# Causal mask of the transposed attention scores: a mask matmul on TensorE in place of GpSimd's affine_select

**Profile.** The page is one execution under the profiler, slowest core; times in us unless marked ns, Lnnn a source line. Parts: engine busy times, 40 slices in busy tenths (PEclk is TensorE's granted clock), DMA queues, the critical chain, the costliest instruction groups (busy, mean ns, idle before and its releaser), DMA issues. The chain is left out here.

```text
span 1644.9 us, 26357 instructions
## 1 busy us (share of the span) xinstructions
PE 1548.2 (94%) x9242; PEld 1063.8 (65%) x9242; DVE 938.4 (57%) x1974; ACT 937.2 (57%) x2632; POOL 477.9 (29%) x725
## 2 busy tenths in 40 slices
PE   7784899999999999999999999999999999999996
PEld 5563444567776656677676656677775567687874
DVE  4454699525576675336765766256758763345332
ACT  3452367775556555766556565756555556746442
POOL 2004021324133221434133222352233213344322
PEclk9895899999999999999999999999999999999998
DMA  6444600001400000202400100123200000020000
GB/s 203 192 178 163 180 6 2 1 1 55 113 27 14 20 23 1 87 10 67 111 5 17 38 1 4 39 72 96 69 5 33 19 4 5 12 79 4 4 7 10
DMA packets 52079, 81.23 MB, mean 49 GB/s; under 512 B 8579, under 2 KB 45560, under 8 KB 49136
## 3 DMA queue, kind: packets, MB, share of 16 engines
q1 hardware_dynamic: 51952, 79.60, 15.0%
HBM read 33.53 MB, written 20.55 MB: 33 GB/s over the span
## 5 line engine op out<-in xcount | busy, mean ns | idle before, releaser
L1226 ACT ACTIVATE U<-bank 128x512 f32<-128x512 f32 x576 | 323.0, 608 | 115.4 <-PE bank L1079 106.1
L1349 DVE TENSOR_REDUCE mxp<-bank 128x1 f32<-128x512 f32 (+3 forms) x608 | 358.1, 652 | 41.9 <-PE bank L1063 27.0
L1264 ACT ACTIVATE prob<-bank,neg 128x77 f32<-128x77 f32 x1024 | 245.1, 354 | 82.2 <-DVE neg L1377 81.5
L1017 POOL TENSOR_TENSOR prob<-prob,rec 128x616 f32<-128x616 f32 x128 | 156.7, 1226 | 342.2 <-DVE rec L1387 334.4
L1377 DVE TENSOR_REDUCE neg<-bank 128x4 f32<-128x308 f32 x256 | 119.4, 471 | 194.9 <-PE bank L1035 191.2
L1061 PE MATMUL bank<-KS,QS 97*128 97x512 bf16 (+3 forms) x768 | 205.8, 332 | 8.6 <-DVE mxp L1349 4.2
L1079 PE MATMUL bank<-QS,KS 99*128 99x512 bf16 (+3 forms) x768 | 198.8, 329 | 5.3 <-ACT U L1226 3.6
L1314 DVE TENSOR_TENSOR cur<-bank,cur 128x256 f32<-128x256 f32 x128 | 53.7, 420 | 194.0 <-PE bank L1035 193.0
L1094 PE MATMUL bank<-U,V 128*17 128x512 f32 (+3 forms) x1536 | 153.4, 490 | 2.4 <-POOL U L991 2.4
L1035 PE MATMUL bank<-A,x4T 128*128 128x308 f32 x512 | 152.1, 424 | 0.0
L1035 PE MATMUL bank<-VW,probT 128*128 128x256 f32 x640 | 146.9, 385 | 1.9 <-ACT probT L1272 1.7
(11 more groups left out here) (164 smaller groups left out, 2349.8 us busy)
## 6 DMA issues: line engine op xcount, KB each, us to landing
QS<-U SPq DMA_DIRECT2D x96, 128.0 KB, 2.4
KS<-U SPq DMA_DIRECT2D x96, 128.0 KB, 2.4
scr_VW<-c_VW SPq DMA_DIRECT2D x4, 1280.0 KB
VW<-scr_VW SPq DMA_DIRECT2D x4, 1280.0 KB, 5.5
scr_A<-c_A SPq DMA_DIRECT2D x4, 1232.0 KB
A<-scr_A SPq DMA_DIRECT2D x4, 1232.0 KB
out_y<-cur SPq DMA_DIRECT2D x32, 128.0 KB, 1.7
U<-in_x SPq DMA_DIRECT2D x24, 128.0 KB, 2.1
```

Of the source, the lines that this page charges most:

```text
L1017: pool.tensor_tensor(x, x, rec16[:, k, i * half:(i + 1) * half].unsqueeze(2).broadcast_to([P, half, M]), ALU.mult).then_inc(signal, 1)
L1226: act.activation(probs[:, k % 2, i % 4, :], have(act, name, b, t, i)[:], ACT.Exp).then_inc(signal, 1)
L1264: last = act.activation(prob[k][:, h * M:(h + 1) * M], o[:, r * M:(r + 1) * M], ACT.Exp, bias=neg16[:, k, h:h + 1])
L1349: dve.reduce_max(mxp[:, t % 2, part, hd:hd + per, y], o[:, 0:per * w].rearrange("p (h n) -> p h n", h=per), AX.X).then_inc(signal, 1)
```

**Old kernel.**

- time, median of 3 (lowest, highest): 1648.93 us (1646.57, 1649.19)
- profiled execution: its time, its span: 1646.57 us, 1644.9 us
- mean granted TensorE clock: 0.975 of full speed
- TensorE matmuls busy: 1548.2 us (94%), 9,242 instructions
- VectorE, ScalarE busy: 938.4 us (57%), 937.2 us (57%)
- GpSimd busy: 477.9 us (29%), 725 instructions

**Reference program.**

```python
scores = jnp.einsum('bhqd,bhkd->bhqk', q, kh) / jnp.sqrt(jnp.float32(D))
...
scores = jnp.where(allowed_pos[None, None], scores, NEG)
causal = jnp.triu(jnp.ones((S, S), bool), k=1)
scores = jnp.where(causal[None, None], -jnp.inf, scores)
p = jax.nn.softmax(scores, axis=-1)
out = jnp.einsum('bhqk,bhkd->bhqd', p, vh)
```

**Modification.** S now masks its own diagonal blocks, as MAX does: behind each score matmul of a diagonal piece, a 128x128 bf16 matmul of `mask` (stationary) by the identity adds the transposed mask into the bank before the exponential. SEL is gone from GpSimd, and VAL no longer waits for it. The scheduler's durations for S grow by the time it assumes for the mask, its SEL operations are gone, and six of its constants have other values, so that the fixed order of all the engines can differ.

```diff
@@ program_ops
-                    us = sum(HALF - p[2] if len(units) == 4 else 2 * P for p in pieces) / 2400
+                    us = sum(HALF - p[2] + P * p[4] if len(units) == 4 else 2 * P + P for p in pieces) / 2400
...
                 op("pe", "VAL", b, w, s, (HALF if len(units) == 4 else 2 * P) * F + 0.22,
-                   *[("act", "S", b, w, 4 * s + u) for u in range(len(units))], ("act", "QKV", b, hf, 7), ("pool", "SEL", b, w, s))
-                if units[0][0][4]:
-                    blocks = sum(len(pieces) for pieces in units)
-                    op("pool", "SEL", b, w, s, 0.2 + 0.15 * blocks, *[("act", "S", b, w, 4 * s + u) for u in range(len(units))])
+                   *[("act", "S", b, w, 4 * s + u) for u in range(len(units))], ("act", "QKV", b, hf, 7))
@@
-PERIOD, FIRST, STRETCH, EAGER = 379.9067, 72.7574, 2.0, 0.0029
-SELF_HALF, SELF_FIRST, SELF_STEP, MAX_AHEAD = 30.4166, 273.9245, 23.2323, 56.5329
-PRE_NORM, PRE_SPLIT, PRE_HALF, FF_PLACE = 160.0, 164.3873, 26.6427, 1.0
+PERIOD, FIRST, STRETCH, EAGER = 379.9067, 83.6077, 2.0, 0.003
+SELF_HALF, SELF_FIRST, SELF_STEP, MAX_AHEAD = 30.4166, 273.9245, 26.5733, 60.0
+PRE_NORM, PRE_SPLIT, PRE_HALF, FF_PLACE = 160.0, 181.7041, 21.4723, 1.0
@@ GpSimd
-                    if name == "SEL":
-
-                        units, k = SLOTS[t // NG][i], SLOT_OF[b, t, i]
-                        for u in range(len(units)):
-                            after(pool, "act", "S", b, t, 4 * i + u)
-                        for c in [piece[3] for piece in units[0]]:
-                            x = probs[:, k % 2, 0:len(units), c:c + P]
-                            last = pool.affine_select(out=x, in_=x, compare_op=ALU.is_ge, fill=0.0, base=0,
-                                                      pattern=[[0, len(units)], [1, P]], channel_multiplier=-1)
-                        last.then_inc(signal, 1)
-                    elif name == "XB":
+                    if name == "XB":
@@ TensorE, S
                             last = pe.matmul(o[:, c:c + n], KS[0:MAX_ROW + 2, j // 4, h, j % 4 * P:(j % 4 + 1) * P], QS[0:MAX_ROW + 2, hf, h, n0:HALF],
-                                             start=True, stop=True)
+                                             start=True, stop=not diag)
+                            if diag:
+                                last = pe.matmul(o[:, c:c + P], mask[:], identb[:], start=False, stop=True)
@@ TensorE, VAL
-                        if units[0][0][4]:
-                            after(pe, "pool", "SEL", b, t, i)
```

More of the change, by code:

```diff
@@ L243, in program_ops @@
     return {k: (us, lat, [a for a in after if a in ops]) for k, (us, lat, after) in ops.items()}
-PERIOD, FIRST, STRETCH, EAGER = 379.9067, 72.7574, 2.0, 0.0029
-SELF_HALF, SELF_FIRST, SELF_STEP, MAX_AHEAD = 30.4166, 273.9245, 23.2323, 56.5329
-PRE_NORM, PRE_SPLIT, PRE_HALF, FF_PLACE = 160.0, 164.3873, 26.6427, 1.0
+PERIOD, FIRST, STRETCH, EAGER = 379.9067, 83.6077, 2.0, 0.003
+SELF_HALF, SELF_FIRST, SELF_STEP, MAX_AHEAD = 30.4166, 273.9245, 26.5733, 60.0
+PRE_NORM, PRE_SPLIT, PRE_HALF, FF_PLACE = 160.0, 181.7041, 21.4723, 1.0
 def group_due(name, b, t, i):
     begin = FIRST + PERIOD * b
-    if name in ("MAX", "MSP", "MT", "MD", "S", "SEL", "VAL", "EVO", "OT"):
+    if name in ("MAX", "MSP", "MT", "MD", "S", "VAL", "EVO", "OT"):
         ahead = MAX_AHEAD if name in ("MAX", "MSP", "MT", "MD") else 0.0
```

**Outcome.** Run time went up by 0.85%.

The changed kernel takes 1661.83 us (median of 5, 1658.11 to 1666.79), against 1648.50 us for the kernel before (median of 5, 1646.57 to 1649.19). The ratio is 1.0085, 95% interval 1.0062 to 1.0107: slower by 0.85%, or 14 us. The forecast was 1671 us, 22.5 us more than before.

What follows compares the result with a forecast made beforehand. TensorE was taken as the bound: 30.7 us of masks less 4 us for the select's wait and 4 us for gaps gives 22.7 us, added to 1648.9 for 1671.6 us; predicted 1671 us, range 1658 to 1682 us.

Steps and rivals of the forecast that it cites:

- The bound: TensorE bounds the kernel where the change acts, with 25.7 us idle in the 1,140 us from 180 to 1320 us.
- The price of the masks: On TensorE, 512 added mask matmuls at 0.06 us between starts add 30.7 us, almost all on the path setting the end.
- the allowance for gaps: 4 us of the masks should fall into short TensorE gaps of the first batch element, whose stretch has 14.7 idle us.
- The select: Removing VAL's wait for GpSimd's select returns 4 us, from 2.4 us idle matmul time and 8.2 us idle weight loads.
- The new order: Strongest opposing case: scheduler closes most idle time at kernel start and end, some 25 us more, giving 1645 us; faster: 0.05.

**Why the prediction was right in direction and 9 us too high.**

The kernel is 14 us slower because 512 mask matmuls were added to the engine that bounds it: with the masks alone added, and nothing else changed, the kernel took 26.0 us more (1675.7 us, ratio 1.0158, interval 1.0128 to 1.0188), and a new order of the instructions gave 9.7 us of that back (about 4 to 16 us, an estimate from the two intervals).

**The bound: right.** The forecast took TensorE as the bound, with 25.7 us idle in the 1,140 us from 180 to 1320. With the masks alone added those stretches have 23.6 us idle and the time grew by 26.0 us; in the changed kernel they have 15.8. GpSimd, relieved of 85 us, changed nothing.

**The price of the masks: right within the scatter.** The forecast was 30.7 us, 512 times the 0.06 us between starts behind the masks that the row-maximum scores (MAX) already had, less 4 us for masks that fall into gaps, so 26.7 us net. Measured were 26.0 us at the old order (21.1 to 31.0) and 25.1 us at the new one. The step of 0.06 us holds for the new masks too: in the trace of the changed kernel the next matmul starts 59 ns behind a mask on average, in the transposed scores as in the row-maximum scores, which is 30.2 us for 512. So most of each mask is paid for, 51 ns of 59. The other 4 us have the size of the allowance for gaps, but the place that the forecast gave them does not show: with the masks alone TensorE is busy for 365.3 us from 180 to 560 us, the same as before, and its idle time over the whole span fell by only 1.4 us (96.7 to 95.3). Where they went stays open, and the interval is wider than they are. The duration of 219 ns that the profile gives a mask would have said 112 us. The Trainium skill, "TensorE: Matmul & The Clock Gate", section "Back-to-back issue gap", gives about 81 ns a matmul for a stream of weight loads and matmuls at 128 columns and about 56 ns for the isolated gap. By the first of these the masks would cost 41 us, an estimate from that page's figure; the streams here, a weight load for every matmul, show 59 ns between starts and 51 ns net (41 to 61 ns by the interval), so the measurement decides for the smaller figure.

**The select: mis-sized, by 4 us.** The forecast gave back 4 us for the waits on GpSimd's select, which were 2.4 us of idle matmul time and 8.2 us of idle weight loads. With the select and its wait taken away, and no mask in the transposed scores, the kernel took 1647.9 us, ratio 1.0001 (0.9987 to 1.0014): nothing, and 2.1 us at most. In that trace 5.2 us more of "issue" (idle time with no releaser in the profile) stand in front of the same weight loads, and TensorE's idle matmul time fell by only 1.8 us. With the masks present, taking the select away moved the ratio from 1.0158 to 1.0144, 2.3 us, inside both intervals, so there neither 0 nor 4 us is excluded.

**The new order: the step that failed.** The sum had no term for it; it stood only as the strongest way to the other side, with some 25 us from idle time at the start and the end of the kernel. It is worth 9.7 us: the change put in at the old order took 1672.0 us (ratio 1.0144, 1.0116 to 1.0173), and with the new order 1661.8 (1.0085, 1.0062 to 1.0107). Without masks the two orders stand at 1.0001 and 0.9933, 11.2 us. Start and end gave little of it: before 180 us and after 1400 us TensorE's idle time fell by about 1.5 us together. From the kernel before to the masks alone, to the change at the old order, to the changed kernel the steps are 26.0, -2.3 and -9.7 us; that they add up to 14.0 us says nothing of each, since each is a difference of neighbours in that chain. At the old order the forecast of 1671 us would have been within 1 us; with terms that the runs give to some microseconds only, and one of them (the select) too large, that is partly luck.

**Where the order gains.** Between the profiled executions of the two orders with masks the span fell by 6.9 us (1671.1 to 1664.2) and TensorE's idle time by 7.2 us (93.8 to 86.6). Of these 3.0 us lie between 180 and 600 us and 3.0 us between 1000 and 1400 us. In the first stretch most of it is one place: at the old order TensorE waited 3.0 us, in two waits, for the next batch element's normalised tiles between 380 and 400 us, with 16.98 us busy of 20 and a granted clock of 0.91, and the changed kernel is busy for 19.41 us there at 1.00. But closing this hole is not enough: the changed kernel with the old constants has no such wait (19.22 us busy, clock 1.00) and still took 1670.6 us, ratio 1.0138. Its clock falls to 0.91 in each of two later stretches of 20 us, 420 to 440 and 540 to 560 us, where that of the changed kernel is 1.00, and from 1000 to 1400 us it is idle for 3.1 us, not 0.9. The Trainium skill, "Perfetto Trace Analysis", section "Matmul Optimizations", says that the matmul engine scales its power with its use, so that matmuls should run back to back. The row with the hole agrees, as the clock is below full there; the rows taken together agree only in part, since the clock was 0.91 in a stretch with 19.45 us busy and 1.00 in one with 18.70 us busy (the kernel before with the new constants, 380 to 400 us).

**What the gain needs.** The new constants alone, on the kernel before, made it slower, 1654.4 us, ratio 1.0051 (1.0034 to 1.0069), part of which can be its lower mean clock (0.970 to 0.974, against 0.971 to 0.977); in its trace the waits for the select are 4.7 us longer. So in these runs the constants gain only together with the scheduler's new durations and without the select. Which of the two they need was not tried, and why the idle time from 1000 to 1400 us falls stays open: it is a sum of waits of at most 0.5 us each.

**What to carry to other kernels.**

On a bound TensorE that is busy for 96% or more of a stretch, price an added matmul by the step between starts in a stream of its like, not by its duration, and expect to pay most of it (51 of 59 ns here). A wait for a helper engine, even one of 10 us in the list of waits, may be worth nothing when it is removed, above all where most of it is idle time of weight loads and not of matmuls. When a change also alters a list scheduler's constants, the change and the order are two changes: run the change at the old order and the constants alone before crediting either, since here the constants were worth 8.7 us with the rest of the change (ratio 1.0138 to 1.0085) and cost 8 us without it (1.0051). The cheapest of the kernels that keep the mask that were run is still the one before, since the new order is worth less than the masks cost.

**What the runs showed of the hardware that had not been expected.**

The matmul's busy time is not a measure of progress to within some microseconds: two kernels with the same 9,754 matmuls (the change at the old order, and the changed kernel with the old constants) had spans of 1671.1 and 1670.3 us, but 1577.3 and 1580.8 us of busy time. Of these 3.5 us, 2.0 lie in the first 180 us, with 574 and 575 matmuls (125.5 and 127.5 us busy); what makes them is not shown. That a matmul's duration says little of what it costs is: a mask shows 219 ns, and the next matmul starts 59 ns behind it. The Trainium skill, "Perfetto Trace Analysis", section "Identifying the Most-Contended Engine", calls matmul busy time a poor measure of how close a kernel is to the roofline, since pipelined instructions look smaller in the trace; no run here measures that closeness.

The granted clock fell to 0.91 in the stretch from 380 to 400 us in three kernels with the old order (0.93 in the fourth, with the masks alone), each with waits of 0.49 and 2.5 us in it, and stood at 1.00 there in the four kernels without the long wait. A long wait is not the only company in which it falls: it was also 0.91 in two stretches with no wait over 0.6 us. And the scatter of one kernel goes with its mean granted clock: of 14 executions of the kernel before, the shortest (1642.90 us) had 0.979 and the longest (1654.08 us) 0.972.
